# The place of ScalarE's copy of the odd keys in the routing stage of a gated two-layer block

### What does this kernel compute?

```python
def _L0_ffn_ref(x, Wg, bg, W1, b1, W2, b2):
    logits = jnp.einsum('bsd,de->bse', x, Wg) + bg
    expert_idx = jnp.argmax(logits, axis=-1)
    ...

def _L1_xattn_ref(x_query, x_context, Wq, Wkv, Wp, bp, ln_g, ln_b):
    ...
    kv = (x_context @ Wkv).reshape(B, Nc, 2, H, D)     # H, D = 16, 16
    k = kv[:, :, 0].transpose(0, 2, 1, 3)
    v = kv[:, :, 1].transpose(0, 2, 1, 3)
    q = layernorm(q, ln_g, ln_b)
    k = layernorm(k, ln_g, ln_b)
    ...

x = x + jnp.tanh(g_xattn[0]) * _L0_xattn_ref(...)
x = x + jnp.tanh(g_ffn[0]) * _L0_ffn_ref(_layernorm(x, axis=-1), ...)
x = x + jnp.tanh(g_xattn[1]) * _L1_xattn_ref(_layernorm(x, axis=-1), ctx_1024, ...)
x = x + jnp.tanh(g_ffn[1]) * _L1_ffn_ref(_layernorm(x, axis=-1), ...)
```

### What does the change do?

ScalarE's copy of the odd keys of block n-1 is issued first in round n, ahead of the squares of block n+2, the logarithm and exponential of block n+1 and the copies of the values of block n+1. Before, it was issued last in the round. No instruction is added or taken away, no operand, buffer or semaphore count changes, and the other engines' programs stay as they are.

```diff
                 copy_values(0)
                 deviate_keys(0)
                 for n in range(KVS):
+                    if n > 0:
+                        copy_odd_keys(n - 1)
                     if n + 2 < KVS:
                         square_keys(n + 2)
                     if n + 1 < KVS:
                         deviate_keys(n + 1)
                         copy_values(n + 1)
-                    if n > 0:
-                        copy_odd_keys(n - 1)
                 copy_odd_keys(KVS - 1)
```

### What did one profiled run look like?

The page is one execution under the profiler, slowest core; times in us unless marked ns, Lnnn a source line. Parts: engine busy times, 40 slices in busy tenths (PEclk is TensorE's granted clock), DMA queues, the critical chain, the costliest instruction groups (busy, mean ns, idle before and its releaser), DMA issues.

```text
span 1411.0 us, 22687 instructions
## 1 busy us (share of the span) xinstructions
PE 1265.0 (90%) x7618; PEld 891.8 (63%) x7618; DVE 648.8 (46%) x1518; ACT 670.9 (48%) x1741; POOL 360.6 (26%) x394
## 2 busy tenths in 40 slices
PE   7996889999468888886789999999999999999987
PEld 3554778888445665654356766676766667666665
DVE  1223511011048777874455455555455454554432
ACT  3332344343235666553345555555555555554532
POOL 2000400000222223101444344333344333432310
PEclk9998999999769999999889999999999999999999
DMA  4020649999500000000000000001001000000000
GB/s 163 15 100 27 231 154 331 314 331 312 185 16 9 9 9 9 2 1 1 17 1 1 1 1 1 1 1 46 1 16 41 21 1 9 9 8 8 1 8 23
DMA packets 57807, 85.84 MB, mean 61 GB/s; under 512 B 7484, under 2 KB 45712, under 8 KB 57712
## 3 DMA queue, kind: packets, MB, share of 16 engines
q1 hardware_dynamic: 55072, 77.40, 16.4%
q0 software_dynamic: 2640, 7.21, 1.4%
HBM read 74.38 MB, written 10.22 MB: 60 GB/s over the span
## 4 chain that ended last, share of the span: by engine, by line
PE 38%; issue 9%; POOL 3%; ACT 1%; DVE 1%; POOLq 0%; ACTq 0%; DVEq 0%; PEldq 0%
PE l_bank L1492 8%; PE l_bank L1552 8%; PE l_bank L1562 6%; PE l_bank L1513 3%; PE l_ps_o L1473 3%; PE l_ps_s L1446 3%; PE l_ps_t L1460 2%; PE l_ps_t L1505 2%; POOL l_R L1832 1%; POOL l_prob L1823 1%; PE l_bank L1537 1%; PE l_bank L1531 1%; ACT l_prob L1683 0%; POOL l_R L1845 0%; ACT l_probT L1690 0%
## 5 line engine op out<-in xcount | busy, mean ns | idle before, releaser
L1823 POOL TENSOR_TENSOR l_prob<-l_prob,l_rsum 128x768 f32<-128x768 f32 x64 | 94.1, 1471 | 411.7 <-DVE l_rsum L1909 411.7
L1492 PE MATMUL l_bank<-wqkv,l_hT 128*128 128x512 f32 x384 | 191.9, 627 | 3.8 <-ACT l_hT L1670 3.8
L1552 PE MATMUL l_bank<-l_centred,w 128*128 128x256 f32 (+1 forms) x704 | 161.1, 382 | 1.4 <-ACT l_centred L1736 1.4
L1683 ACT ACTIVATE l_prob<-l_prob,l_peak 128x128 f32<-128x128 f32 (+1 forms) x256 | 114.1, 448 | 74.1 <-DVE l_peak L1902 73.9
L1552 PEld LDWEIGHTS l_bank<-l_centred,w 128*128 128x128 f32 (+1 forms) x704 | 129.0, 188 | 21.2 <-issue 4.5
L1902 DVE CUSTOM_DVE_ANT_0 l_prob<-l_ps_s,l_mask 128x128 f32<-128x128 f32 (+1 forms) x256 | 75.9, 352 | 97.7 <-PE l_ps_s L1446 97.7
L1492 PEld LDWEIGHTS l_bank<-wqkv,l_hT 128*128 128x128 f32 x384 | 69.3, 196 | 72.5 <-issue 71.7
L1087 ACT ACTIVATE h_prob<-h_ps_s,h_peak 128x256 f32<-128x256 f32 x256 | 98.8, 495 | 2.6 <-DVE h_peak L1170 2.6
L967 PE MATMUL h_ps_t<-const,h_prob 128*128 128x128 f32 x512 | 76.1, 282 | 23.1 <-DVE h_probT L1177 20.0
L1562 PE MATMUL l_bank<-l_hid,w 128*128 128x256 f32 (+1 forms) x384 | 95.5, 393 | 0.7 <-DVE l_hid L1956 0.7
L1956 DVE SCALAR_TENSOR_TENSOR l_hid<-l_bank,cols,l_gelu 128x256 f32<-128x256 f32 x96 | 46.3, 482 | 103.3 <-ACT l_gelu L1744 103.3
(11 more groups left out here) (202 smaller groups left out, 2152.1 us busy)
## 6 DMA issues: line engine op xcount, KB each, us to landing
m_w<-W SPq DMA_DIRECT2D x46, 1024.0 KB, 7.7
wqkv<-F_wqkv SPq DMA_DIRECT2D x2, 1536.0 KB, 6.9
sorted_x<-a_zeros SPq DMA_DIRECT2D x1, 2944.0 KB, 12.0
m_b<-b SPq DMA_DIRECT2D x23, 128.0 KB, 8.8
m_xr<-sorted_x SPq DMA_DIRECT2D x23, 128.0 KB, 5.8
sorted_y<-m_y POOLq DMA_DIRECT2D x23, 128.0 KB, 6.3
w<-F_w SPq DMA_DIRECT2D x2, 1386.0 KB, 8.9
a_ctx<-ctxT SPq DMA_DIRECT2D x4, 512.0 KB, 4.5
```

The costliest lines, as they stand in the source:

```text
L1492: mm = nc.tensor.matmul(ps("qkv"[n] + str(t), unit)[:], hT[:, c, t * P:(t + 1) * P], wqkv[:, c, n * INNER:(n + 1) * INNER], start=(c == 0) ...
L1552: mm = nc.tensor.matmul(to[0:m, n * S:(n + 1) * S], w1[:, c, start:start + m], centred[:, c, :], start=(c == 0), stop=(c == C - 1))
L1683: op = nc.scalar.activation(part, part, ACT.Exp, scale=-1.0, bias=peak[g % 2][:, e, w:w + 1], accum_out=sums[g % 2][:, e, w:w + 1])
L1823: nc.gpsimd.tensor_tensor(blocks, blocks, spread(rsum[g % 2][:, :, 1:4], P, 3), ALU.mult).then_inc(prob_done.sem, 1)
```

### How long did it take before?

| | |
|---|---|
| time, median of 3 runs (lowest, highest) | 1410.35 us (1405.43, 1411.65) |
| the profiled execution's own time | 1412.79 us |
| its span | 1411.0 us |
| busy over the span: TensorE, ScalarE, VectorE, GpSimd | 90%, 48%, 46%, 26% |
| 150 to 190 us, end of routing: TensorE busy, ScalarE, VectorE, granted clock | 31.35 us, 17.27 us, 16.49 us, 0.99 |
| 190 to 205 us, first experts: TensorE busy, granted clock | 15.00 us, 0.91 |
| 235 to 282 us, experts: TensorE busy, granted clock, share of the DMA engines | 45.45 of 47 us, 1.00, 0.96 |

### What happened to the run time?

Run time went down by 0.55%.

| | before | after |
|---|---|---|
| time, median of 8 runs (lowest, highest) | 1410.67 us (1405.43, 1413.28) | 1402.31 us (1401.37, 1404.56) |
| ratio of the times, 95% interval | | 0.9945 (0.9931 to 0.9959) |
| span of the profiled execution | 1411.0 us | 1400.1 us |
| keys' first transposes to experts' first | 154.36 to 187.89: 33.53 us | 152.65 to 179.30: 26.65 us |

The kernel is faster by 0.55%, with an interval of 0.41 to 0.69%; taken of 1410.67 us, that is 5.8 to 9.7 us.

The account below looks back on a forecast made before the run. TensorE, held back by ScalarE's odd copy, was taken to pace the routing stage; six waits giving back some 6.8 us, less 0.2 us in the short rounds, net about 6.6 us, made 1403.8 us, range 1399.5 to 1408.5.

Parts of the forecast that it names:

- The main cause: Routing stage: ScalarE's odd copy is tied to values TensorE makes 3 us later; the change unties this.
- Who paces the stage: Routing stage, about 141 to 188 us: TensorE, held back by ScalarE; seven waits of odd transposes, 6.3 us in all.
- ScalarE's other work: In a round, square, log and exponential come 0.7 us later but stay hidden behind 3.4 us of TensorE's work.
- What a wait is worth: Ahead of the odd transposes, each of six waits gives back 1.13 us, some 6.8 us.
- The short rounds: Two rounds without keys: ScalarE's line (2.7 us) is as long as TensorE's work (2.6 us); estimated 0.2 us lost.
- The last block: The seventh wait, about 0.4 us, has no values between its copies and stays.
- The passage to the end: Experts' first transposes move from 187.89 to near 181.3; rows don't gate, weights move too, the shift should reach the end.
- The feared loss: Later square and log delay VectorE's scaling; TensorE's clock falls below 0.91, costing 8 us in the experts: 1412 us.

### Why was the prediction right, and where a term was off?

**The main cause.** TensorE's transposes of a block's odd keys waited for ScalarE to empty their bank of the block before. ScalarE emptied it only after copying values that TensorE made in between, 3.5 us after the transposes had ended. Moving the odd copy ahead of those values' copies cuts that tie. The stretch from the first transposes of the keys to the experts' first ones fell from 33.53 to 26.65 us, by 6.88 us. One link of the chain in the kernel before: the odd transposes of one block, the values made after them, their copies on ScalarE, and only then the odd copy.

```profile
160.27 0.66 PE L607 MATMUL m_ps_y<-const,m_hid 128*128 128x128 f32 x4 [0.98 <-ACT head_keys L691]
...
162.49 1.89 PE L586 MATMUL m_ps_y<-head_wkv,m_w 128*128 128x256 f32 x8
...
164.42 0.37 ACT L674 COPY head_values<-m_ps_y 128x256 f32<-128x256 f32 x1 [3.24 <-PE m_ps_y L586]
...
164.69 0.38 ACT L675 COPY head_values<-m_ps_y 128x256 f32<-128x256 f32 x1
...
164.95 0.79 ACT L691 ACTIVATE head_keys<-m_ps_y,head_cols 128x512 f32<-128x512 f32 x1
...
165.63 0.61 ACT L680 ACTIVATE m_hid<-m_ps_h 128x512 f32<-128x512 f32 x1
```

Two runs show that it is this tie, and neither the odd copy's place at the head of ScalarE's round nor ScalarE's load. With the copy put just ahead of the values' copies, behind squares, logarithm and exponential, the stretch was again 26.65 us (the whole kernel 1402.35 us, with the copy at the head 1402.31). With ScalarE's old order but TensorE's values projected ahead of its keys it was 28.83 us, four of the seven waits gone and the three left that have no keys behind the values. The Trainium skill, PSUM — Partial Sum Buffer, Engine vs sequencer instructions, says that ScalarE's queue is strictly first in, first out, and that matmuls start in program order. The traces agree: the odd copy, whose transposes had ended at 160.93, began only at 164.95, behind the values' copies at 164.42 and 164.69, and TensorE did no keys or values while its odd transposes waited 0.98 us.

**Who paces the stage.** The prediction held that TensorE does, held back by waits for the odd bank of 6.3 us in seven pieces. Right: after the change a round with keys takes 4.33 us, which is TensorE's eight transposes (0.87), keys (1.73) and values (1.73) end to end.

**ScalarE's other work.** The prediction had squares, logarithm and exponential come 0.7 us later, by the odd copy put ahead of them, and stay hidden. Hidden they stayed, but they came only 0.34 us later: counted from the block's even transposes, the squares began after 1.75 us (163.06 - 161.31) where it had been 1.41 (165.63 - 164.22). They had stood behind an odd copy before, too, that of one block earlier. ScalarE's kinds of work follow one another as before, and only the block whose odd keys are copied has changed.

**What a wait is worth.** It was put at 1.13 us for each of six. Measured by the distance from one block's even transposes to the next: three rounds went from 5.53 to 4.33 us (3 x 1.20), two without keys from 3.80 to 2.73 (2 x 1.07), and from the seventh block's even transposes to the experts' first it went from 5.01 to 3.87 us (1.14). Together 6.88 us, where the prediction had 6.6 (6.8 less 0.2 for the short rounds). The recorded idle time, 0.98 us each, is less than a wait was worth: four even transposes alone are recorded with 0.60 us, where in a burst the next four follow after 0.43, and from the start of the odd ones to the keys it took 0.49 us after a wait, 0.44 in a burst. The waiting time itself was free to fill: six transposes of constants ahead of each of the seven waits (42 in all) left the stretch at 33.50 us.

**The short rounds.** The prediction expected 0.2 us to be lost in the two rounds without keys, because ScalarE's line would be as long as TensorE's work. The size was near (two periods of 2.73 us against the 2.60 us of transposes and values, 0.26 us), but the trace points to another reason. ScalarE was not late: ahead of the values' copy of the first of them it sat idle for 1.72 us, and the next one (172.90) began 0.04 us after its matmuls had ended. What held TensorE was the single bank of the values. The copy of one block's values began at 170.17, when its matmuls had ended, and was over at 170.82; the next block's first weights went in at 170.87, together with the first matmul, where in a round with keys they go in 0.2 us ahead of it (163.70 against 163.91).

```profile
170.17 0.37 ACT L674 COPY head_values<-m_ps_y 128x256 f32<-128x256 f32 x1 [1.72 <-PE m_ps_y L586]
170.44 0.38 ACT L675 COPY head_values<-m_ps_y 128x256 f32<-128x256 f32 x1
...
170.87 1.59 PEld L586 LDWEIGHTS m_ps_y<-head_wkv,m_w 128*128 128x128 f32 x8
170.87 1.99 PE L586 MATMUL m_ps_y<-head_wkv,m_w 128*128 128x256 f32 x8
```

No run with a second bank for the values tested this.

**The last block.** A wait of about 0.4 us was expected to stay. The one for ScalarE went, and a wait of 0.56 us for VectorE's copy of the even keys came in its place. No projections lie between the last two blocks, and the even bank is the one needed first: its copy ended at 176.88 and the even transposes followed at 177.02, while the copy of the odd bank, over at 177.28, was hidden behind them.

**The passage to the end.** The prediction said that rows and weights wouldn't gate the experts, and that the shift would reach the end. It did: the first rows were issued at 167.46, 11.8 us before TensorE turned them at 179.30, and the wait recorded there is for VectorE's copy of the last even keys. From the experts' first transposes to the end of the span it was 1220.8 us after the change, and 1220.8 and 1223.1 us in two traces of the kernel before; with the copy in the middle of the round 1220.7, with TensorE's values ahead of its keys 1221.4, with the waits filled 1223.8.

**The feared loss.** It was feared that TensorE's clock, 0.91 after this stage in the trace of before, would fall lower as the gaps between the bursts closed, and cost 8 us. It was 1.00 there. The fall of before did not belong to the program: the granted clock was 0.54 and 0.61 in two stretches of 2 us in one trace of the kernel before (0.54 is near the lower of its levels, 1.2 GHz), and 1.00 in another trace of the same program, with TensorE busy for 2.62 of the 5 us before in both. None of the four traces of other orders or with filled waits shows it either. The fall cost 0.87 us, 24.02 us against 23.15 for the first three tiles. What brought it about in that one trace isn't known.

**What stays open.** The prediction's single number, 1403.8 us, was a saving of 0.46%, and it gave staying within half a per cent a little more chance (0.53) than a larger gain (0.43); measured was 0.55%, with an interval that lies on both sides of the half. The medians differ by 8.4 us, 1.5 us more than the stage gives. The interval (5.8 to 9.7 us) holds 6.9 us, and the two traces of the kernel before differ by 2.55 us ahead of the stage and 2.35 us behind it with one program, so this remainder needs no cause in the change; none was shown for it either, and that the measured time came out below the forecast is for its larger part this remainder.

### What carries over to other kernels?

When an engine waits for a copy, look where that copy stands in its engine's line and what the instruction just ahead of it waits for: if that is work which the waiting engine itself makes later, the two are tied into a chain, and its length, not anybody's load, sets the period. The fix is to put the copy ahead of the instruction that waits for later work; where among the others it stands made no difference here (26.65 us both ways). Price such a wait by the start-to-start distance of the neighbouring instructions against what they need in a burst (1.58 against 0.43 us), not by the idle time alone (0.98 us), and compare stage lengths within the traces before believing a difference of medians of a few microseconds.

### What was not expected of the hardware?

One program in two traces reached the same place of the routing stage, the keys' first transposes, at 154.36 and at 151.81 us, 2.5 us apart, and the stretch behind it took 33.53 us in both. From 60 to 85 us the granted clock was 0.93 in the slower one and 1.00 in the other; whether that makes up the whole of the 2.5 us wasn't worked out. A wait can also cost time without a record of its own. In the two rounds without keys no idle time stands ahead of the values' matmuls, yet from the burst ahead of them to the next it took 2.73 us instead of 2.60.
